# Audio tower: where expert 1's weights are loaded and split, when tables are made, and filler matmuls in the fill

**Profile.** The page is one execution under the profiler, slowest core; times in us unless marked ns, Lnnn a source line. Parts: engine busy times, 40 slices in busy tenths (PEclk is TensorE's granted clock), DMA queues, the critical chain, the costliest instruction groups (busy, mean ns, idle before and its releaser), DMA issues.

```text
span 903.1 us, 16228 instructions
## 1 busy us (share of the span) xinstructions
PE 845.8 (94%) x4976; PEld 643.4 (71%) x4976; DVE 661.9 (73%) x1377; ACT 425.3 (47%) x1259; POOL 473.5 (52%) x389
## 2 busy tenths in 40 slices
PE   6989999999999999887999995999999999999993
PEld 3566666666666666655565674888889999888883
DVE  3588888888888888834775634888778888887862
ACT  1346666666666666531111214555555555555530
POOL 3446666666666667620000042277677776667763
PEclk7589999999999999989999997999999999999997
DMA  4431111111111110000101034566666656566522
GB/s 93 117 72 35 48 47 48 48 46 48 46 48 47 46 46 28 11 10 11 34 18 35 18 95 128 128 140 142 155 136 137 135 136 136 135 132 139 127 30 23
DMA packets 71695, 68.86 MB, mean 76 GB/s; under 512 B 35342, under 2 KB 59663, under 8 KB 71632
## 3 DMA queue, kind: packets, MB, share of 16 engines
q1 hardware_dynamic: 30466, 55.08, 22.2%
q0 software_dynamic: 40960, 12.99, 10.2%
q10 hardware_dynamic: 206, 0.01, 0.0%
HBM read 55.08 MB, written 12.44 MB: 75 GB/s over the span
## 4 chain that ended last, share of the span: by engine, by line
PE 70%; DVE 12%; issue 6%; POOL 4%; DMA 3%; ACT 2%; SPq 2%; POOLq 0%; DVEq 0%; ACTq 0%
PE bank L1268 50%; PE bank L1578 8%; DVE ks L862 5%; PE bank L1580 4%; DVE prob L938 3%; PE bank L1420 2%; DVE ssum L932 1%; PE bank L1532 1%; DMA raw_in<-in_w_rem 1%; PE bank L1328 1%; PE bank L1412 1%; POOL ks L567 1%; SPq L409 1%; ACT kT L696 1%; PE bank L1407 1%
## 5 line engine op out<-in xcount | busy, mean ns | idle before, releaser
L623 POOL DMA_INDIRECT out_h<-base,idx_s x64 | 142.7, 2230 | 81.9 <-DVE base L1198 47.7
L792 ACT ACTIVATE silu<-bank 128x496 f32<-128x496 f32 x96 | 56.1, 586 | 131.2 <-PE bank L1268 129.0
L1578 PE MATMUL bank<-w_down,act_hi 128*124 128x384 f32 x384 | 109.9, 356 | 2.2 <-DVE act_lo L1213 2.2
L1206 DVE TENSOR_TENSOR act_sh<-silu,bank 128x496 f32<-128x496 f32 x96 | 64.3, 670 | 59.4 <-PE bank L1268 49.9
L1268 PE MATMUL bank<-ks,qT 128*64 128x372 f32 (+3 forms) x512 | 99.5, 510 | 3.7 <-POOL ks L567 3.7
L1580 PE MATMUL bank<-w_down,act_lo 128*124 128x192 f32 x384 | 96.4, 251 | 0.0
L604 POOL DMA_INDIRECT xg<-rows_scratch,idx_g x56 | 74.3, 1327 | 33.4 <-issue 26.9
L567 POOL TENSOR_TENSOR ks<-kT,mix_in 64x1488 f32<-64x1488 f32 x32 | 85.4, 2667 | 3.0 <-ACT kT L696 2.9
L1268 PE MATMUL bank<-x_hi,w_hi 128*128 128x496 f32 x192 | 76.4, 398 | 10.3 <-DVE act_sh L1206 9.6
L1268 PE MATMUL bank<-x_hi,w_lo 128*128 128x496 f32 x192 | 75.0, 391 | 0.0
L1398 PE MATMUL bank<-vs,probT 128*64 128x192 f32 (+1 forms) x768 | 74.1, 345 | 0.9 <-ACT row L711 0.9
(11 more groups left out here) (170 smaller groups left out, 1909.2 us busy)
## 6 DMA issues: line engine op xcount, KB each, us to landing
raw_in<-in_w_main SPq DMA_DIRECT2D x16, 768.0 KB, 5.7
raw_in<-in_w_rem SPq DMA_DIRECT2D x32, 384.0 KB, 7.2
raw_down<-in_wd SPq DMA_DIRECT2D x16, 576.0 KB, 5.0
xT_in<-in_xT SPq DMA_DIRECT2D x32, 186.0 KB, 2.9
xp_in<-in_xp SPq DMA_DIRECT2D x32, 186.0 KB
rows_scratch<-row SPq DMA_DIRECT2D x32, 100.8 KB
out_h<-base SPq DMA_DIRECT2D x8, 372.0 KB
out_h<-base,idx_s POOLq DMA_INDIRECT x64, 7.0
```

The source lines that it names most:

```text
L623: pool.indirect_dma_start(out=out_rows, out_offset=bass.IndirectOffsetOnAxis(ap=idx_s[p][:, j:j + 1].bitcast(U32), axis=0), in_=yo[p][:, j ...
L1206: dve.tensor_tensor(act_full[f % 2], silu[f % 2][:], ps_u[f % 2][:, 0:CAP], ALU.mult).then_inc(act_ready, 1)
L1578: nc.tensor.matmul(ps_y[j % 2][0:SLOTS, 0:2 * C], act_hi[p][:, f, slots], w_down[p][:, f].rearrange("p a c -> p (a c)"), start=(f == 0), s ...
```

**Timings so far.**

| | us |
|---|---|
| median of 3 runs | 899.8 |
| lowest, highest | 896.12, 904.85 |
| the profiled execution | 904.95 |
| its span | 903.1 |

**Computes.**

```python
h = tok(x)        # softmax-weighted mean of two frames: 64 x 62 tokens
h = h + attn(layernorm(h), w_qkv, b_qkv, w_l, b_l, w_w, b_w, w_proj, b_proj)
n = layernorm(h)
scores = sigmoid(n @ gate_weight.T)
topk_score, topk_ids = top_k(scores.T, 496)          # per expert
xg = n[topk_ids]
out = silu(xg @ Wg) * (xg @ Wu) @ Wd * topk_score    # per expert
y = zeros.at[topk_ids].add(out)
h = h + y + silu(n @ Ws_g.T) * (n @ Ws_u.T) @ Ws_d.T
```

**Change tried.** Expert 1's load is issued as soon as expert 0's low parts are made, with no wait for the gather, and ScalarE splits its high part inside expert 0, as for every other expert. Table operations are made one per step from step 1. GpSimd makes the keys of tile 0 ahead of the frame differences in step -1. TensorE gets two more filler matmuls after step -2, one after step -1, and one in step 0 ahead of the transposes of the probabilities.

```diff
-LEAD, TABLES_FROM, LAST = -3, 28, TILES + 3
+LEAD, TABLES_FROM, LAST = -3, 1, TILES + 3
...
-            sp.wait_ge(gathered[0], 64)
             next_in(1)
...
+            def remaining_keys(t, p):
+
+                if isinstance(t, int) and t == 0:
+                    pool.wait_ge(mix_in_loaded, 16 * (KC + 1))
+                pool.wait_ge(k_ready, upto(t, 0))
+                count_ge(pool, s_mm, 2 * upto(t, -2))
+                pool.tensor_tensor(ks[p][0:REM, 1], kT[p][:].unsqueeze(1).to_broadcast([REM, HEADS, TT]),
+                                   mix_in[0:REM, 1, :].unsqueeze(2).to_broadcast([REM, HEADS, TT]),
+                                   ALU.mult).then_inc(ks1_ready, 1)
...
+                if i == -1:
+                    remaining_keys(0, 0)
                 if live(i, 3):
...
-                if live(i, 1):
...
+                if i >= 0 and live(i, 1):
+                    remaining_keys(i + 1, (par + 1) % 2)
...
-            def expert(e, p, first=False, last=False):
+            def expert(e, p, last=False):
...
-                if not first and not last:
+                if not last:
                     split_high(e + 1, 1 - p, 0)
                     split_high(e + 1, 1 - p, 1)
...
             x_high(0, 0)
-            split_high(1, 1, 0)
-            split_high(1, 1, 1)
...
-            expert(0, 0, first=True)
+            expert(0, 0)
...
+                if i == 0:
+                    busy(1)
                 if live(i, 0):
                     t, p = i, par
                     pe.wait_ge(prob_ready, upto(t, 0))
...
                 if i == LEAD + 1:
-                    busy(2)
+                    busy(4)
+                if i == LEAD + 2:
+                    busy(1)
```

**Outcome.** New time over old: 0.9873, so faster.

| | before | after |
|---|---|---|
| median, us | 902.33 (4 runs, 896.12 to 906.06) | 890.91 (887.31 to 891.33 in three runs) |
| profiled execution, us | 904.95 | 890.49 |
| its span, us | 903.1 | 888.6 |
| its mean granted clock | 0.959 | 0.975 |

The ratio is 0.9873, 95% interval 0.9828 to 0.9917: 1.3% faster, 11.4 us by the medians. A fourth execution after took 1317.69 us at a granted clock of 0.578; medians in this document are of all executions, ratios leave out such slow ones (over 1.5% above the fastest of their kernel).

The account below looks back on a forecast made before the run. TensorE was taken to set the pace nearly everywhere, standing still in the two places the change touches. Expert part, first keys, filler and tables summed as 899.8 - 8 - 3.5 - 5 - 1 = about 882 us, range 872 to 892.

Parts of the forecast that it names:

- Expert 0's standstill goes: Expert 0, after its first two column blocks: TensorE's 9.65 us wait for ScalarE goes, through the earlier load and later split.
- 9.65 and 2 off and 2.5 back: Expert 0: 9.65 us wait gone, 2 us from slow matmuls behind it, about 2.5 us returning as a wait before block 4.
- The sum of minus 8 for the expert part: Expert 0: net minus 8 us from the removed wait and slow matmuls, less the wait for the split and the load's cost.
- the 1 to 4 us that the load was let cost: At the gather before expert 0: expert 1's early load shares the queues with it, costing 1 to 4 us.
- The first keys, 3 to 4 us: Kernel start: GpSimd makes the first keys before the frame difference; TensorE waited 3.74 us for them; minus 3 to 4 us.
- The filler holds the clock for two steps, 5 us: First two steps, at half clock before: if filler holds the clock, each loses 3 to 5 us; six chances in ten; minus 5.
- The tables, 1 us: Tile steps: one table operation fits GpSimd's 2.52 us idle time in each; the late tiles gain about 1 us.

**Why the prediction was right, and which of its terms were off.**

The forecast was 882 us, a gain of 18 us, range 872 to 892. The measured gain is 11.4 us (890.91 us, ratio 0.9873), 1 us inside the upper end of the range. The direction was right and the mechanism in expert 0 was right; two of the three terms were too large and one too small, so that the time lies in the range partly because the errors offset each other.

**The main cause.** Three gains of nearly equal size. With only the earlier first keys and the filler the kernel took 897.4 us against 902.74, with only the expert part 898.43, with only the spread tables 898.38: ratios of 0.995, 0.9954 and 0.9965, each interval clear of 1, 1.31% together against the 1.27% of the whole change. By the medians they are 5.3, 4.3 and 4.4 us, where the forecast had 8.5, 8 and 1.

**Expert 0's standstill goes: right.** TensorE waited 9.65 us ahead of the third of expert 0's six column blocks, because ScalarE stood for 9.81 us on expert 1's weights before it made the SiLUs of expert 0. After the change that wait is gone and 1.70 us are left ahead of the fifth block (2.5 were forecast). From expert 0's first block to the fifth block of expert 2 the trace of the changed kernel needs 55.3 us where the one before needs 64.4, 9.05 less; the forecast's parts for this stretch, 9.65 and 2 off and 2.5 back, come to 9.15.

**The sum of minus 8 for the expert part: too large, in its price for the load.** Those 9.15 us less the 1 to 4 us that the load was let cost beside the gather are 5.2 to 8.2, so that minus 8 took the cost at its lowest. In the trace of the changed kernel the load cost 5 us. The gather's first use came 12.1 us after its issue before and 15.5 us after it now, 3.4 us more. For 3.27 us of that TensorE idles and the clock falls, and the transposes and the shared product behind the gap take 1.89 and 4.04 us where they took 1.03 and 2.12; from the start of the transposes to the first block it is 5.26 us, not 3.65. So the first block starts 20.8 us behind the gather's issue, not 15.7. The windows of the two traces show it, the kernel after first (columns: window, its length, busy of TensorE, weight loads, VectorE, ScalarE and GpSimd, then granted clock, DMA share, GB/s):

```profile
523.00:529.00 6.00, 2.47 (x14) 2.20 (x15) 0.76 (x2) 0.00 (x0) 2.58 (x2) 0.88 1.06 210
529.00:534.00 5.00, 5.00 (x20) 4.86 (x20) 1.34 (x2) 1.03 (x2) 0.00 (x0) 0.50 0.35 84
```

and before:

```profile
534.00:540.00 6.00, 5.28 (x33) 4.91 (x34) 2.21 (x4) 1.03 (x2) 2.49 (x2) 1.00 0.58 156
```

The granted clock is 0.50, the lower of its two levels (1.2 GHz), right behind the wait for the gather, and 1.00 (2.4 GHz) where there was no such wait. In six traces with the early load the first use of the gathered rows came 12.9 to 16.6 us after the issue; in five where the load waited, 12.0 to 12.5 us. The Trainium skill (DMA: Bandwidth & Descriptors, section on queues, rings and completion order) says that each DMA engine takes packets from the queues it has work for in turn; the later gather beside a load agrees with that. The cost differs between executions: in those six traces TensorE waited 0.69, 2.17, 2.48, 2.85, 3.27 and 4.40 us for the rows, only the three longest waits were followed by slow matmuls, and the first block started 0.9 to 5.3 us later than without the early load. The term of 8 us is 4.0 in the two traces (80.08 to 76.07 us from the gather's issue to expert 2) and 4.3 by the median of the part alone. With the load late and only the split moved, the kernel took 887.98 us and the same stage 74.34, as long as the average of the six traces with the early load (74.2): the gain comes from ScalarE's order, and what loading early saves behind the gather it costs ahead of it.

**The first keys, 3 to 4 us: right where they stand, not shown in the end.** The scores started at 19.11 instead of 22.46. With the keys alone put back they started at 22.58 us, but the median (890.7 us) did not move.

**The filler holds the clock for two steps, 5 us: true in part, and not shown to be the filler's.** From the first scores to those of step 2 four traces with the old start need 31.2 to 32.1 us. Five traces with earlier keys and filler need 29.7, 26.2, 25.9, 25.6 and 23.2 us, 1.5 to 9 less. The changed kernel's own trace is the worst of them: it kept the clock through most of step 0 (1.48 us for the score matmuls, 2.75 before) and lost it in step 1, which took 17.5 us against 16.6. In the other four the first scores of step 1 took 1.48 us, but in three of them the second score group of step 0 ran at half clock (2.67 to 2.75 us). So the forecast's 5 us for the two steps is near the middle. That the filler brings them is not shown: with the earlier keys and no filler the two steps took 27.2 us, and with the filler and the old keys 25.9. With the filler alone taken out the kernel took 891.07 us, as with it. Keys and filler together were forecast at 8.5 us and measure 5.3 alone; with both taken out of the changed kernel it took 894.46 us, 3.5 more, or 893.11 without its one execution of 902.9. Part of the rest is given back when the clock is kept: with only keys and filler changed a later step waited for its frames and took 12.8 us, where it takes 11.1 when nothing is late. Why the frames are late there, perhaps the first expert's weights ahead of them, was not tried.

**The tables, 1 us: too small.** The forecast counted that one operation fits in a 2.52 us gap (right: the wait is 1.97 us with it, and middle tiles still take 11.09 us) and missed what the delay of 0.5 us does behind it. Eight operations in a row made one reciprocal deviation late, the gap of TensorE grew from 0.81 to 1.30 us, and the value product behind it ran slowly, 3.70 us against 2.17. Step 29 took 14.19 us before and 12.06 after. The gap of 1.30 us is in all four traces with late tables; in three the product took 3.14 to 3.70 us and the step 14.2 to 15.8, in one the product kept its 2.17 and the step took 12.5. With spread tables the step took 12.06 us in six of seven traces. From step 29 to the gather four traces with late tables need 167.8 to 169.9 us, seven with spread tables 164.9 to 166.8. The tables alone gave 4.4 us by the medians and about 3.2 by the ratio (0.9965).

What stays open: how the start's gain divides between keys and filler, since the medians with either undone (891.07 and 890.7 us) cannot be told from 890.91; whether the three gains overlap by a few us; and whether the load would be better late, since 887.98 us (ratio 0.9807, 0.9719 to 0.9894) overlaps 0.9873 (0.9828 to 0.9917).

**What to carry to other kernels.**

Look at what an in-order engine has standing between two pieces of urgent work: here a split that waited 9.81 us for a load made TensorE wait 9.65 us, and moving it past the urgent work took 5.7 us off that stage (80.08 to 74.34) with the load no sooner. Price a delay of TensorE with the half clock that may follow: here a gap half a microsecond longer came with a step 29 longer by 2 us or more in three traces of four, and a 3.27 us wait cost 1.6 us more in the 20 matmuls behind it. When executions of one kernel lie 10 us apart, make each part alone with a dozen timings; one trace shows where a gain arises and not how large it is.

**What the runs showed that was not expected.**

**The same kernel takes different clocks.** Five executions of the changed kernel with the earlier keys and the filler taken out:

| us | 887.76 | 890.6 | 893.11 | 895.82 | 897.4 |
|---|---|---|---|---|---|
| mean granted clock | 0.977 | 0.974 | 0.968 | 0.966 | 0.964 |

Time falls as the clock rises in all five. A gap of TensorE that is harmless in one execution is followed by half clock in another. The trace of the changed kernel and that of the kernel that only put the gather wait back run the same way to 29.3 us, each start within 0.07 us, and both have the same wait of 2.12 us ahead of the transposes of the probabilities. Behind it the changed kernel's transposes took 1.52 us and its score matmuls at 31.28 took 2.75:

```profile
29.38 1.52 PE L1423 MATMUL bank<-ident,prob 126*128 126x126 f32 x6 [2.12 <-DVE prob L939]
```

In the other they took 0.87 and 1.48 us:

```profile
29.32 0.87 PE L1424 MATMUL bank<-ident,prob 126*128 126x126 f32 x6 [2.12 <-DVE prob L940]
...
31.33 1.48 PE L1270 MATMUL bank<-ks,qT 128*64 128x372 f32 x8 [1.15 <-POOL ks L537]
...
54.80 1.48 PE L1270 MATMUL bank<-ks,qT 128*64 128x372 f32 x8 [0.99 <-POOL ks L537]
...
61.27 0.42 PE L1355 MATMUL bank<-ident,row 124*96 124x124 f32 x2 [1.70 <-DVE row L852]
...
63.51 3.67 PE L1400 MATMUL bank<-vs,probT 128*64 128x192 f32 x24
```

The latter trace is 5.1 us ahead at the fourth score group (54.80 against 59.86) and 1.5 us ahead at step 29 (346.72 against 348.26): a gap of 1.70 us at 61 us was followed by a slow value product (3.67 us) and took most of it.

**A VectorE operation takes as long as the GpSimd operation beside it.** In the kernel after, step 29:

```profile
351.51 2.15 POOL L369 TENSOR_TENSOR vs<-v_sb,mix_out 128x1152 f32<-128x1152 f32 x1
...
351.68 2.10 DVE L851 TENSOR_SCALAR row<-h_all,stats,rstd 124x192 f32<-124x192 f32 x1 [0.45 <-POOL rstd L545]
```

The normalisation of a row takes 2.10 us here, where no frame differences are left and the product of 2.15 us starts first. In a middle tile a frame difference of 0.71 us starts first and it takes 0.66 us:

```profile
340.43 0.71 POOL L555 TENSOR_TENSOR dT<-xT_in 96x248 f32<-96x248 f32 x1
...
340.60 0.66 DVE L851 TENSOR_SCALAR row<-h_all,stats,rstd 124x192 f32<-124x192 f32 x1 [0.45 <-POOL rstd L545]
```

Both times VectorE ends 0.12 us behind GpSimd, at 353.78 behind 353.66 us and at 341.26 behind 341.14. The long form takes 2.10 us before the change too, and it stands right ahead of TensorE's gap of 0.81 us in these steps. The Trainium skill (SBUF — State Buffer, section on the two separate sides) says that the port pair that VectorE and GpSimd share is an exclusive lock, and that a GpSimd operation that starts first holds it for the whole instruction against a VectorE operation in a mode that uses both ports; the ends agree, and which mode this VectorE operation ran in is not shown by a run here.
